# Moving one unit of work between two phases of a software pipeline, and four calls within its engine queues

## The chip, the cores and the metric

The kernel runs on one core of a Trainium2 chip. The metric is device time in microseconds of one launch. TensorE (PE) does matmuls and transposes, VectorE (DVE) elementwise work, ScalarE (ACT) activations and copies out of PSUM, SyncE (SP) issues the DMAs. Each engine runs its own queue in order; semaphores tie them together.

## The reference

Four graph layers run one after the other on `x` of (16 graphs, 512 nodes, 64 features) with one adjacency matrix per graph, each followed by a residual and a layer norm. Only the first is touched by the change:

```python
x = _layernorm(x + _L0(x, adj, mask))      # 0.25, 0.5 and 0.75 quantile of the neighbours, then an MLP
x = _layernorm(x + _L1(x, adj))            # normalised graph convolution
x = _layernorm(x + _L2(x, adj))            # batch norm, second graph convolution
x = _layernorm(x + _L3(x, adj))            # message MLP and a gated unit
# inside _L0, per graph:
neigh = (adj_ > 0) & ~eye
skip  = where(nb > 10, (nb + 1) // 2, 1)   # drop some neighbours of nodes with many
vals  = where(adj_d > 0, x, inf); s = sort(vals, axis=neighbours)
agg   = sum of weight * interpolated quantile of s, per node and feature
y     = relu((x + agg) @ W1 + b1) @ W2 + b2
```

## The kernel before

Sorting is done once, over all graphs. After that each graph's quantiles are found by counting: the 512 ranks of a feature lie in 16 groups, PE counts with matmuls how many neighbours of a node fall in each group (`chunk`, L554), DVE and ACT find the group, the bit in it and so an index, and then the value that belongs to the index is looked up.

The loop over the 16 graphs is unrolled and software-pipelined. In one period four graphs are in work: graph t (called b in `select`) has its group counts turned into indices; graph p = t + 1 has its adjacency made ready; graph l = t - 1 has its values looked up; graph d = t - 2 goes through the dense layers. A period has a phase `select`, with four tiles i of 128 nodes, and a phase `region`. Each engine has its own copy of both, with the order of calls written by hand.

The look-up of a graph is 48 **units**. A unit u is, in order: `spread` on PE (L567, two matmuls into the one broadcast bank of `bcast`), a `hot` tile on ACT (L1006), `lookup` on PE (L580, six matmuls), `value` on DVE (L1394, writes `prod`), and, in pairs after odd units, `total` on PE (L589). PE issues `spread` (u + 2) ahead of `lookup` (u). `spread` (u) waits until `hot` (u - 1) is made; `lookup` (u) waits for `hot` (u) and for `prod` (u - 2); `value` (u) waits for `lookup` (u) and for the `near` tile that SP's queue loads (`places`).

Which units run where is set by tables. `PLACES[i]` lists after which of ten places in tile i of `select` DVE runs a unit; `LEAD[i]` is the number of units before tile i; `AHEAD` and `SUM_AT` steer PE and ACT in `select`. `LATE = LEAD[4]` is the number of units in `select`, 24, and `STEP[n]` is the unit up to which each engine has run at step n of `region`: 24, 25, 26, 28, 29, 30, 32, 34, 36, 37, 38, 40, 42, 44, 46, 48.

Other names of the steps: `chunk` (b, i, n) writes ring bank n % 2 and waits for ACT's copy of chunk n - 2. `turn_idx` transposes nine index tiles into two halves of `bcast` (L650, L652), which ACT copies to `idx_t` and `idx_bt` (L1127); it waits for `idx_ready`, DVE's last step of `bits_next`. `count_neighbours` (L514) makes the neighbour counts; DVE's `middles` (first line L1348) reads them and tells `nb_read` and, at its end, `middle_ready`. `count_up` (L524) of row tile 1 waits for `nb_read`, those of tiles 2 and 3 for ACT's `apart_from` of 0 and 1. `apart_from` (L922) of row tile i waits for `middle_ready`, for `count_up` (i), and for DVE's `drop` (i - 2) (L1363), which reads the buffer it reuses. `dense_third` (L626), `gcn_middle`, `dense_last` belong to graph d. In the tail of the region DVE runs `bits_last`, a norm and `limits` between steps 12 and 13.

Of the kernel before, what the change touches and what calls it, by code (L numbers as in the profile page):

```python
# [35 lines left out]
DEEP = 4  # L36
HOT = 3
NEAR = 6
PLACES = ((6, 7, 8), (1, 4, 5, 6, 8, 9), (3, 4, 5, 6, 8, 9), (1, 3, 4, 5, 6, 7, 7, 8, 9))
LEAD = [sum(len(p) for p in PLACES[:i]) for i in range(NT + 1)]  # L40
AHEAD = (0, 0, 1, 3)
SUM_AT = (4, 5, 6, 4)
LATE = LEAD[NT]
STEP = [LATE + n for n in (0, 1, 2, 4, 5, 6, 8, 10, 12, 13, 14, 16, 18, 20, 22, 24)]
UNITS = K * GROUPS
TURNS = K + K // 2

# [63 lines left out]
def build(nc, x_in, adj_in, mask_in, w0a, b0a, w0b, b0b, k1, gamma, beta, w2, b2,  # L111
          w3a, b3a, w3b, b3b, w_ih, b_ih, w_hh, b_hh, out):
    ctx = ExitStack()
    with ctx:
# [338 lines left out]
        def _(pe):  # L453
# [43 lines left out]
            def units(l, n):  # L497

                while l is not None and issued[0] < n:
                    u = issued[0]  # L500
                    if u + 2 < UNITS:
                        spread(l, u + 2)
                    lookup(l, u)
                    if u % 2 and u >= 3:
                        total(l, u - 3)
                        total(l, u - 2)
                    issued[0] += 1
# [40 lines left out]
            def chunk(b, i, n):  # L548

                u = CW * i + n  # L550
                if u >= 2:
                    pe.wait_ge(S["cw_ev"], NT * CW * b + u - 1)
                for j in range(NT):
                    ins = mm(ring[u % 2][:, :], kept_t[:, j, P * i:P * i + P], member[:, j, n // 2, 512 * (n % 2):512 * (n % 2) + 512],  # L554
                             start=(j == 0), stop=(j == NT - 1))
                ins.then_inc(S["cw_ps"], 1)
# [85 lines left out]
            def turn_idx(b):  # L642

                pe.wait_ge(S["idx_ready"], b + 1)
                for u in range(TURNS):
                    if u >= 2:
                        pe.wait_ge(S["idxT_ev"], TURNS * b + u - 1)
                    for i in range(NT):
                        if u < K:
                            ins = tp(bcast[:, u % 2, :].bitcast(F16)[:, P * i:P * i + P], idx[:, i, u, :, :, :].rearrange("p b d e -> p (b d e)"), identh[:, :])  # L650
                        else:
                            ins = tp(bcast[:, u % 2, :].bitcast(BF16)[:, P * i:P * i + P], idx_b[:, i, P * (u - K):P * (u - K) + P], identb[:, :])  # L652
                    ins.then_inc(S["idxT_ps"], 1)

            def sum_first(b, i):

# [16 lines left out]
            def select(b, l):  # L673

                if l is not None:
                    spread(l, 0)
                    spread(l, 1)
                    units(l, 2)
                if not b:
                    for n in range(4):  # L680
                        chunk(b, 1, n)
                chunk(b, 1, 4)
                units(l, 3)
                chunk(b, 1, 5)
                sum_first(b, 0)
                sum_size(b, 0)
                chunk(b, 1, 6)
                units(l, LEAD[1] + 1)
                chunk(b, 1, 7)
                for i in range(1, NT):  # L690
                    for s in range(10):
                        if i + 1 < NT and s < CW:
                            chunk(b, i + 1, s)
                        units(l, min(LEAD[i] + AHEAD[i] + s, LEAD[i + 1]))
                        if s == SUM_AT[i] - 1:
                            sum_first(b, i)
                        if s == SUM_AT[i]:
                            sum_size(b, i)
                pe.wait_ge(S["cw_ev"], NT * CW * b + NT * CW)

            def region(t, p, l, d):
# [59 lines left out]
                    total(l, UNITS - 1)  # L761
                    gather(l)
                if p is not None:
                    chunk(p, 1, 0)
                    chunk(p, 1, 1)
                if t is not None:
                    turn_idx(t)
                if p is not None:
                    chunk(p, 1, 2)
                    chunk(p, 1, 3)  # L770
                if t is not None:
                    pe.wait_ge(S["idxT_ev"], TURNS * t + TURNS)
                issued[0] = 0

            turn_adj(0)
# [92 lines left out]
        def _(act):  # L868
# [126 lines left out]
            def units(l, n):  # L995

                while l is not None and spread_to[0] < min(n, UNITS):
                    spread(l, spread_to[0])
                    spread_to[0] += 1
# [69 lines left out]
            def region(t, p, l, d):  # L1069
# [20 lines left out]
                if p is not None:  # L1090
                    apart_from(p, 0)
                    apart_from(p, 1)
                units(l, STEP[8] + 2)
                if p is not None:
                    apart_from(p, 2)
                    apart_from(p, 3)
# [90 lines left out]
        def _(dve):  # L1187
# [210 lines left out]
            def units(l, n):  # L1398
                while l is not None and valued[0] < n:
                    value(l, valued[0])  # L1400
                    valued[0] += 1
# [244 lines left out]
            def region(t_of, p, l, d):  # L1646
# [18 lines left out]
                units(l, STEP[5])  # L1665
                if d is not None:
                    gcn_start(d)
                if p is not None:
                    middles(p)
                if t_of is not None:  # L1670
                    pop(wl, x2, x4, x8, t)
                if p is not None:
                    members(p, 1)
                units(l, STEP[6])
                if t_of is not None:
                    bits_second()
                units(l, STEP[7])
# [192 lines left out]
```

## Time and profile before

| | |
|---|---|
| time, median of three runs | 3704.5 us (3703.22 to 3705.9) |
| the profiled execution: its time, its span | 3705.9 us, 3704.1 us |
| DVE busy | 3181.8 us (86%) |
| PE busy, weight loads | 2640.1 us (71%), 1201.0 us |
| ACT busy | 1946.7 us (53%) |
| mean granted TensorE clock | 0.822 of full speed |

Busy shares are means over a sort (DVE alone, to about 600 us), the pipelined loop (about 600 to 3300 us) and the last two layers. Only the loop is touched. In a row of the timeline the first number is the start in us from the span's start, the second how long the group took, then engine, line, operation, output <- input, shape, the count of instructions, and in brackets how long the engine sat idle before it and what ended that.

### The profile page before, as it was taken

What the parts mean: (1) busy time and instruction counts of PE and PEld (TensorE: products, weight loads), DVE (VectorE), ACT (ScalarE), POOL (GpSimd) and SP (SyncE); (2) the same over time, 40 slices, a digit from 0 to 9 for tenths busy, and PEclk for the clock granted to TensorE, in tenths of its full rate; (3) what the DMA queues carried; (4) which work ended last, traced back from release to release, by engine and by line L of the source; (5) the groups of instructions that cost most, each with busy time, mean ns of one, the idle gap of its engine ahead of it and who ended that gap; (6) DMA issues with size and microseconds to landing.
All of it is one profiled execution on the core that took longest, in us unless ns stands there. A gap on an engine that the chain in (4) does not pass through costs nothing. (4 is left out here: it accounts for less than half of the span.)

```text
span 3704.1 us, 48769 instructions
## 1 busy us (share of the span) xinstructions
PE 2640.1 (71%) x17098; PEld 1201.0 (32%) x17098; DVE 3181.8 (86%) x5858; ACT 1946.7 (53%) x2672; POOL 8.0 (0%) x21
## 2 busy tenths in 40 slices
PE   0000144888888888888788888787888888887896
PEld 0000022333333333333333333333333333333665
DVE  8999989888988989898989898989898888855676
ACT  2114443656656565656565656565656666553232
POOL 0000000000000000000000000000000000000000
PEclk6555576988989988989898989898989889888777
DMA  1001000333232323232322323232322232332011
GB/s 37 0 0 57 6 0 21 54 53 54 43 55 44 57 39 58 41 57 41 57 40 55 44 53 60 35 60 38 57 49 53 47 55 42 43 63 44 33 34 34
DMA packets 242849, 158.50 MB, mean 43 GB/s; under 512 B 126504, under 2 KB 228026, under 8 KB 242362
## 3 DMA queue, kind: packets, MB, share of 16 engines
q1 hardware_dynamic: 238490, 154.49, 23.7%
q8 instruction: 130, 2.13, 0.2%
q10 hardware_dynamic: 4128, 1.05, 0.2%
q14 instruction: 101, 0.83, 0.1%
HBM read 40.14 MB, written 14.70 MB: 15 GB/s over the span
## 5 line engine op out<-in xcount | busy, mean ns | idle before, releaser
L1006 ACT ACTIVATE hot<-bcast,consts 128x1024 bf16<-128x1024 f32 x744 | 829.5, 1115 | 498.5 <-PE bcast L567 497.8
L580 PE MATMUL rows<-hot,table 128*64 128x512 bf16 x4608 | 734.9, 430 | 112.7 <-DVE prod L1394 110.3
L1394 DVE SCALAR_TENSOR_TENSOR prod<-near,consts,rows 128x512 f32<-128x512 bf16 x768 | 561.2, 744 | 263.6 <-PE rows L580 210.6
L554 PE MATMUL ring<-member,neigh_t 128*128 128x512 bf16 x2048 | 542.7, 405 | 75.6 <-ACT words L967 50.2
L589 PE MATMUL found_bank<-prod,consts 128*64 128x512 f32 x1536 | 428.9, 635 | 4.9 <-DVE prod L1394 4.9
L567 PE MATMUL bcast<-idx_t,consts 32*128 32x512 f16 x1488 | 317.2, 417 | 111.8 <-ACT hot L1006 110.7
L580 PEld LDWEIGHTS rows<-hot,table 128*64 128x64 bf16 x4608 | 226.8, 116 | 408.9 <-issue 300.7
L554 PEld LDWEIGHTS ring<-member,neigh_t 128*128 128x128 bf16 x2048 | 182.1, 102 | 422.4 <-issue 121.6
L492 PE MATMUL ring<-identb,adj_b 128*128 128x128 bf16 x256 | 35.4, 272 | 366.6 <-ACT adj_b L894 354.0
L567 PEld LDWEIGHTS bcast<-idx_t,consts 32*128 32x128 f16 x1488 | 73.0, 92 | 455.6 <-ACT hot L1006 302.1
L967 ACT ACTIVATE words<-ring 128x512 uint16<-128x512 f32 x256 | 146.8, 594 | 136.0 <-PE ring L554 135.5
L1453 DVE TENSOR_TENSOR picked<-picked 128x3072 uint16<-128x3072 uint16 (+2 forms) x192 | 208.5, 1086 | 1.7
L975 ACT ACTIVATE below<-cnt,edge 128x960 bf16<-128x960 f16 x192 | 205.8, 1089 | 1.6
L589 PEld LDWEIGHTS found_bank<-prod,consts 128*64 128x64 f32 x1536 | 124.0, 151 | 88.7 <-issue 32.7
L492 PEld LDWEIGHTS ring<-identb,adj_b 128*128 128x128 bf16 x256 | 21.5, 120 | 397.7 <-issue 338.4
L888 ACT ACTIVATE keys<-keys 128x1024 f32<-128x1024 f32 (+7 forms) x72 | 35.5, 540 | 210.5 <-DVE keys L1254 210.5
L967 ACT ACTIVATE late<-ring 128x512 bf16<-128x512 f32 x128 | 76.6, 600 | 110.9 <-PE ring L554 110.9
L935 ACT ACTIVATE swap<-swapped 128x2048 f16<-128x2048 uint8 (+8 forms) x45 | 73.8, 1643 | 109.2 <-DVE delta L1286 102.8
L1334 DVE TENSOR_TENSOR member<-words,shares 128x3072 bf16<-128x3072 bf16 x64 | 112.1, 1751 | 0.0
L1412 DVE TENSOR_TENSOR picked<-below,late 128x3072 uint16<-128x3072 bf16 x64 | 112.0, 1750 | 0.0
L1446 DVE TENSOR_TENSOR picked<-below,late 128x3072 uint16<-128x3072 bf16 x64 | 112.0, 1750 | 0.0
L1433 DVE TENSOR_TENSOR picked<-picked,first_at 128x2880 bf16<-128x2880 bf16 x64 | 106.1, 1658 | 2.2
(332 smaller groups left out, 4323.0 us busy)
## 6 DMA issues: line engine op xcount, KB each, us to landing
near<-idx_bt SPq DMA_DIRECT2D x768, 128.0 KB
late<-in_adj_dram SPq DMA_DIRECT2D x16, 1024.0 KB, 5.5
adjt_d<-late SPq DMA_DIRECT2D x16, 512.0 KB, 2.7
adj_l<-adjt_d SPq DMA_DIRECT2D x16, 512.0 KB, 6.0
adj_s<-adjt_d SPq DMA_DIRECT2D x16, 512.0 KB, 3.7
parts_d<-parts SPq DMA_DIRECT2D x6, 512.0 KB, 5.1
table<-parts_d SPq DMA_DIRECT2D x192, 16.0 KB, 2.2
out_dram<-x_all SPq DMA_DIRECT2D x4, 512.0 KB, 3.8
```

What stands on the lines that cost most here:

```text
L554: ins = mm(ring[u % 2][:, :], kept_t[:, j, P * i:P * i + P], member[:, j, n // 2, 512 * (n % 2):512 * (n % 2) + 512], start=(j == 0), stop ...
L567: ins = mm(to[:, h, :], sel_a[r:r + 32, at:at + P], idx_t[r:r + 32, k, :], start=True, stop=True, tile_position=(r, 0))
L580: ins = mm(rows[u % 2][C * h:C * h + C, :], table[:, s, GROUPS * h + g8, :], hot[:, u % HOT, h, :], start=(s == 0), stop=(s == 2))
L589: mm(found_bank[C * h:C * h + C, :], sum_to[:, g8, :], prod[:, u % DEEP, :], start=(u < 2), stop=(u == UNITS - 1), skip_group_check=True). ...
L967: run(dst, ring[u % 2][:, :], ACT.Copy).then_inc(S["cw_ev"], 1)
L975: ins = run(below[:, i % 2, k, 0:(G - 1) * C], cnt2[:, i % 2, 0:(G - 1) * C], ACT.Sigmoid, bias=edge[:, i, k:k + 1], scale=-STEEP)
L1006: run(hot[:, u % HOT].rearrange(flat), spread_bank(l, u)[0][:, 0:2, :].rearrange(flat), ACT.Relu, bias=eq_bias[:, :]).then_inc(S["hot_read ...
L1334: tt(member[:, j, 1:4, :].rearrange("p s (g c) -> p s g c", g=G), own[:, :, :].unsqueeze(1).to_broadcast([P, 3, G, C]), shares[:, :, j, :] ...
L1394: stt(out=prod[:, u % DEEP, :], in0=near[:, u % NEAR, :], scalar=iota_b[:, :], in1=rows[u % 2][:, :], op0=ALU.is_equal, op1=ALU.mult).then ...
L1412: did(tt(picked[:, w], below[:, i % 2], change[:, w, :].unsqueeze(1).to_broadcast([P, TAUS, G * C]), ALU.mult))
L1446: tt(picked[:, 2], below[:, i % 2], change[:, 2, :].unsqueeze(1).to_broadcast([P, TAUS, G * C]), ALU.mult).then_inc(S["mask_used"], 1)
L1453: then(tt(a[:, :, 0:n], a[:, :, 0:n], a[:, :, n:2 * n], ALU.bitwise_xor))
```

## The change

It puts one more unit into `select` (25 in place of 24): tile 0 gets a place 9 and tile 1 loses its place 1, so that DVE runs unit 3 earlier; tile 3 gets a place 2. `AHEAD[1]` goes to -1 and `units(l, LEAD[1] + 1)` to `LEAD[1]`, which leaves PE's and ACT's targets in tiles 0 to 2 the same numbers. `STEP[0]` to `STEP[12]` are one higher than before, 13 to 15 as before. At the end of a period PE runs all four chunks (1, 0..3) of graph p ahead of `turn_idx`. ACT runs `apart_from` 2 and 3 after `STEP[7] + 2` units, no longer after `STEP[8] + 2`. DVE runs `middles` after the units of `STEP[6]`, no longer before `pop` and `members` (1).

```diff
-PLACES = ((6, 7, 8), (1, 4, 5, 6, 8, 9), (3, 4, 5, 6, 8, 9), (1, 3, 4, 5, 6, 7, 7, 8, 9))
+PLACES = ((6, 7, 8, 9), (4, 5, 6, 8, 9), (3, 4, 5, 6, 8, 9), (1, 2, 3, 4, 5, 6, 7, 7, 8, 9))
 LEAD = [sum(len(p) for p in PLACES[:i]) for i in range(NT + 1)]
-AHEAD = (0, 0, 1, 3)
+AHEAD = (0, -1, 1, 3)
 SUM_AT = (4, 5, 6, 4)
 LATE = LEAD[NT]
-STEP = [LATE + n for n in (0, 1, 2, 4, 5, 6, 8, 10, 12, 13, 14, 16, 18, 20, 22, 24)]
+STEP = [LATE + n for n in (0, 1, 2, 4, 5, 6, 8, 10, 12, 13, 14, 16, 18, 19, 21, 23)]
@@ PE, turn_idx
                     ins.then_inc(S["idxT_ps"], 1)
+                pe.wait_ge(S["idxT_ev"], TURNS * b + TURNS)
@@ PE, select
                 chunk(b, 1, 6)
-                units(l, LEAD[1] + 1)
+                units(l, LEAD[1])
                 chunk(b, 1, 7)
@@ PE, region
                 if p is not None:
-                    chunk(p, 1, 0)
-                    chunk(p, 1, 1)
+                    for n in range(4):
+                        chunk(p, 1, n)
                 if t is not None:
                     turn_idx(t)
-                if p is not None:
-                    chunk(p, 1, 2)
-                    chunk(p, 1, 3)
-                if t is not None:
-                    pe.wait_ge(S["idxT_ev"], TURNS * t + TURNS)
                 issued[0] = 0
@@ ACT, region
                     apart_from(p, 0)
                     apart_from(p, 1)
-                units(l, STEP[8] + 2)
+                units(l, STEP[7] + 2)
                 if p is not None:
                     apart_from(p, 2)
                     apart_from(p, 3)
@@ DVE, region
                 if d is not None:
                     gcn_start(d)
-                if p is not None:
-                    middles(p)
                 if t_of is not None:
                     pop(wl, x2, x4, x8, t)
                 if p is not None:
                     members(p, 1)
                 units(l, STEP[6])
+                if p is not None:
+                    middles(p)
                 if t_of is not None:
                     bits_second()
```

## Rows read from the trace of the kernel before

**Rows 1.** Busy time by stretch: stretch, length, busy us of each engine, clock, DMA.
```profile
1200.00:2200.00 1000.00, 833.20 (x5389) 352.37 (x5389) 881.40 (x1683) 610.14 (x841) 0.00 (x0) 0.89 0.30 50
```
**Rows 2.** Instructions that write `x_now`, once per graph: ns, first and last start.
```profile
L1067 ACT ACTIVATE x_now<-x_all x15: 405/407/407, 724.8 to 3199.4; 128x256 f32<-128x256 f32 x15
```
**Rows 3.** Waits: who <- for whom, us in total, times, longest.
```profile
DVE prod L1394 <- PE rows L580: 210.6, 195, 3.4
```
**Rows 4.** Timeline of PE around the index transposes.
```profile
1511.29 1.90 PE L554 MATMUL ring<-member,neigh_t 128*128 128x512 bf16 x8
...
1520.57 3.62 PE L554 MATMUL ring<-member,neigh_t 128*128 128x512 bf16 x8
1524.12 0.43 PE L567 MATMUL bcast<-idx_t,consts 32*128 32x512 f16 x2
```
**Rows 5.** Timeline of ACT in the same stretch.
```profile
1514.88 1.07 ACT L967 ACTIVATE cnt<-ring 128x512 f16<-128x512 f32 x2
1515.83 2.18 ACT L1127 ACTIVATE idx_t<-bcast 128x512 f16<-128x512 f16 x4
...
1520.81 0.60 ACT L1127 ACTIVATE idx_bt<-bcast 128x512 bf16<-128x512 bf16 x1 [0.21 <-PE bcast L652]
```
**Rows 6.** Timeline of DVE, tiles 0 to 2 of `select`: an xor, units 3 and 8.
```profile
1534.08 0.55 DVE L1453 TENSOR_TENSOR picked<-picked 128x768 uint16<-128x768 uint16 x1
...
1539.09 0.75 DVE L1394 SCALAR_TENSOR_TENSOR prod<-near,consts,rows 128x512 f32<-128x512 bf16 x1 [0.98 <-PE rows L580]
...
1558.54 0.75 DVE L1394 SCALAR_TENSOR_TENSOR prod<-near,consts,rows 128x512 f32<-128x512 bf16 x1 [2.92 <-PE rows L580]
```
**Rows 7.** Timeline of PE, tile 3: a spread, lookup 16, and the totals after lookup 23.
```profile
1586.08 0.39 PE L567 MATMUL bcast<-idx_t,consts 32*128 32x512 f16 x2 [1.17 <-ACT hot L1006]
1586.39 0.84 PE L580 MATMUL rows<-hot,table 128*64 128x512 bf16 x6
...
1601.53 1.03 PE L589 MATMUL found_bank<-prod,consts 128*64 128x512 f32 x4
```
**Rows 8.** Timeline of DVE, units 23 and 24.
```profile
1601.92 0.75 DVE L1394 SCALAR_TENSOR_TENSOR prod<-near,consts,rows 128x512 f32<-128x512 bf16 x1 [0.38 <-PE rows L580]
...
1604.93 0.75 DVE L1394 SCALAR_TENSOR_TENSOR prod<-near,consts,rows 128x512 f32<-128x512 bf16 x1 [0.61 <-PE rows L580]
```
**Rows 9.** Timeline of DVE, region: `middles`, what follows it, and two pairs of units.
```profile
1630.33 0.16 DVE L1348 TENSOR_SCALAR small<-ring 128x4 f32<-128x4 f32 x1
...
1631.82 0.36 DVE L1483 TENSOR_SCALAR picked<-result 128x768 uint16<-128x768 uint16 x1
...
1638.33 1.40 DVE L1394 SCALAR_TENSOR_TENSOR prod<-near,consts,rows 128x512 f32<-128x512 bf16 x2
...
1642.08 1.41 DVE L1394 SCALAR_TENSOR_TENSOR prod<-near,consts,rows 128x512 f32<-128x512 bf16 x2
```
**Rows 10.** Timeline of PE in the same stretch: a lookup, both counts, `dense_third`.
```profile
1632.68 1.50 PE L580 MATMUL rows<-hot,table 128*64 128x512 bf16 x6
...
1635.82 1.77 PE L524 MATMUL ring<-consts,neigh_t 128*128 128x512 bf16 x8
1637.51 1.10 PE L626 MATMUL bcast<-k_s,sum_t 64*128 64x64 f32 x8
```
**Rows 11.** Timeline of ACT: a `hot` tile and `apart_from` 2 and 3.
```profile
1645.33 1.12 ACT L1006 ACTIVATE hot<-bcast,consts 128x1024 bf16<-128x1024 f32 x1 [0.49 <-PE bcast L567]
1646.38 1.35 ACT L922 ACTIVATE apart_of<-ring,small 128x512 f16<-128x512 f32 x2
```
**Rows 12.** Timeline of DVE in the tail: units 42 and 43, unit 45.
```profile
1673.12 1.41 DVE L1394 SCALAR_TENSOR_TENSOR prod<-near,consts,rows 128x512 f32<-128x512 bf16 x2
...
1677.23 0.75 DVE L1394 SCALAR_TENSOR_TENSOR prod<-near,consts,rows 128x512 f32<-128x512 bf16 x1 [1.12 <-PE rows L580]
```
**Rows 13.** Timeline of PE in the tail: lookup 44.
```profile
1674.02 1.14 PE L580 MATMUL rows<-hot,table 128*64 128x512 bf16 x6 [2.38 <-DVE prod L1394]
```
**Rows 14.** Busy time by stretch, as in rows 1; the clock is the third number from the end.
```profile
1654.00:1656.00 2.00, 2.00 (x12) 0.89 (x12) 1.92 (x5) 1.94 (x7) 0.00 (x0) 0.50 0.33 37
```

## The prediction

> **What bounds the kernel now.** I read the busy shares by stretch first. Over the steady part VectorE (DVE) is busy 881 of 1000 us [rows 1], and the copy into `x_now`, made once per graph, starts 15 times between 724.8 and 3199.4 us [rows 2]: a period of 2474.6 / 14 = 176.8 us. So DVE idles about 21 us of each period. The table of waits shows where most of that goes: 210.6 us over the whole run are waits of `value` (L1394) for the rows that TensorE (PE) looks up [rows 3], some 13 us per graph; the rest are gaps of small operations. I then followed one period (1510 to 1690 us) on DVE, PE and ScalarE (ACT) in the timeline. The pattern repeats in the other 13 periods within a few tenths, so one serves for all. What the reader is to see: DVE has no wait of size from 1605 to 1674 us, and there any stall put into its queue is paid in full; from the end of the index transposes (1521) to unit 8 (1558.5) the chain runs through PE and ACT and DVE waits; in the tail DVE waits again.
>
> I name units by number, and let l, p, d, t be the four graphs of a region.
>
> **Part A: chunks (1,2) and (1,3) ahead of `turn_idx`.** Before, chunks (1,0), (1,1) run at 1511.29, and the later two fill 3.62 us behind the last transposes, ahead of the first spread at 1524.12 [rows 4]. That looks like 3.6 us to win, as ACT has its last index copy done at 1520.81 + 0.60 = 1521.41 and then waits for the spread. But chunk (1,2) needs the ring bank that ACT frees with its two `cnt` copies, at 1514.88 to 1515.95, and the index copies begin at 1515.83, at once behind them [rows 5]. So the two chunks cannot fill the wait for DVE's indices: they start at 1515.5, and at the 0.95 us per chunk of 1511.29 (eight matmuls in 1.90) they end at 1517.3. The first group of transposes and its copy come behind: copying starts at about 1518.0 instead of 1515.83, lasts the same 5.58 us (1521.41 - 1515.83), ends at 1523.6, and the spread follows at 1523.8. Gain 0.3 us. If the chunks run at the 1.81 us each of 1520.57, they end at 1519.1 and the spread moves to about 1525.4: a loss of 1.3. I take -0.3; bounds -0.5 and +1.3.
>
> **Part B: unit 3 from tile 1 to the end of tile 0.** PE's order there is unchanged (with `AHEAD[1]` -1 on `LEAD[1]` 4 the targets are the same numbers, and so are ACT's). DVE comes to the new place behind the xor of 1534.08, at 1534.6, but row 3 has let it start only at 1539.09, where it already waited 0.98 [rows 6]. It now waits 4.4 us there, and the three operations that used to lie between come after it. This puts DVE about 1.5 us later through unit 7. At unit 8 it waited 2.92 us for PE [rows 6], and PE's queue in between needs nothing of DVE that is within 1.5 us of late. Cost 0; were that cover gone, 1.5.
>
> **Part C: unit 24 into tile 3.** `place(2)` asks for unit 16, whose lookup starts at 1586.39 and takes 0.84, behind a spread of 0.39 that waited for ACT [rows 7]. DVE gets to the new place ahead of it and waits; the rest of the tile closes up, and unit 24 again is set by PE: lookup 23 and its totals end at 1601.53 + 1.03 = 1602.56, then spread 0.39 and lookup 0.84, 1603.8, and unit 24 runs on DVE at about 1604.0 to 1604.7. Between units 23 and 24 DVE has 1604.93 - 0.61 - (1601.92 + 0.67) = 1.7 us of other work [rows 8], which now stands before unit 25. That unit ends at 1607.0, while unit 24 ended at 1605.6. So the region starts +1.4 us late, with one unit more done. Bounds: +0.7 (the unit's own time, no stall) and +2.2 (if the 1.5 us wait at unit 16 stands whole).
>
> From here each step N of the region stands before unit N + 1 as it stood before N, so I keep the old times as a frame and add the shift.
>
> **Part D: `middles` behind two units.** It tells `nb_read`, for which PE's `count_up` (1) waits. The old call begins at 1630.33. The new one begins behind the unit pair that starts at 1638.33, less the 1.5 us that `middles` itself took, from 1630.33 to 1631.82: the pair ends at 1638.15 and `nb_read` comes 0.3 later, 1638.45 [rows 9]. PE ran both counts at 1635.82 (1.77 us, so 0.9 for one) and `dense_third` (1.10) from 1637.51 [rows 10]; `count_up` (1) now starts at 1638.5 and ends at 1639.2, `dense_third` at 1640.3, spread and lookup 33 at 1641.5, its totals at 1642.5, spread and lookup 34 at about 1643.5. DVE ends unit 33 at 1642.75 and wants unit 34: a wait of about 0.9. `middles` frees no wait where it stood. Bounds 0 and +2.4 (all of PE's steps at the lower clock, whose lookup is the 1.50 of [rows 10]).
>
> **Part E: `apart_from` 2 and 3 two units earlier in ACT's queue.** `apart_from` (2) reuses a buffer that DVE's `drop` (0) must have read, and so waits for it. Before, ACT made two more `hot` tiles first, the second at 1645.33, and then both `apart_of` tiles at 1646.38 [rows 11], just as `drop` (0) ended. Now hot 37 is queued behind that wait. PE issues spread 38 before lookup 36, and the one broadcast bank makes spread 38 wait for hot 37. So DVE's unit 36, right behind `drop` (1), waits for this chain: `drop` (1) ends, `apart_from` (3) 0.65, hot 37 1.11, spread 0.39, lookup 0.84, and 0.2 to DVE: 3.2 us, of which unit 35 (0.67) covers some. Net +2.4, counting hand-overs. In exchange `drop` (2), which never waits, gets its input earlier, which is worth nothing. Bounds 0 and +3.5 (lookup at the lower clock and its queue).
>
> **Part F: one unit fewer between steps 12 and 13.** Before, DVE ran units 42 and 43 from 1673.12, and PE could start lookup 44 only at 1674.02, after 2.38 us of waiting for unit 42; unit 45 came at 1677.23, after two waits, 4.1 us behind the first of the pair [rows 12, 13]. Now unit 42 is done before the long stretch of `bits_last`, norm and `limits`, so lookup 44 lies under them, and only lookup 45 waits for unit 43: unit 45 comes 0.67 + 0.1 + 1.1 + 0.2 = 2.1 us behind unit 43's start. Gain 2.0, for DVE and for the chunks that PE has queued behind. Bounds -0.7 and -2.5. Two short waits of 0.2 to 0.3 us further up are taken in by the lateness, -0.2.
>
> **Sum.** Per period -0.3 + 0 + 1.4 + 0.9 + 2.4 - 2.0 - 0.2 = +2.2 us. Graphs 1 to 14 have it whole: +30.8. Graph 15 has only part C and some of F, about +1. Together +32. Against the profiled execution (span 3704.1, its own time 3705.9) this is 3738; against the median 3704.5, which is 1.4 us below that execution, 3736.5 us.
>
> **The SP queue.** `places` now runs to 25 before the hold for `mask_used`, so one more `near` DMA goes ahead of `load_adj`. It waits for unit 18, which is done before the tile's mask is read; nothing moves.
>
> **Rivals.**
> *The clock tips over.* The granted clock is at the lower level, 1.2 GHz, from 1654 to 1656, after PE waited [rows 14], and the chunks take 3.62 us at 1520.57 for the 1.90 of 1511.29 [rows 4]. The new waits of PE in parts D and E could put lookups, totals and `dense_last` at that level, and part A's chunks too. Prices: A +1.3, D +2.4, E +3.0, so C and F bring the period to +4.5 or so: 14 x 4.5 = +63, 3768 us. For it: PE's wait in E is close to 3 us by the chain above. Against it: PE comes out of it into 2 us of dense work that is off DVE's path. The Trainium skill ("TensorE: Matmul & The Clock Gate", HAM oscillation) warns that bursts parted by waits start cold each time; by that rule the new waits would cost more than their length. The stretch at 1654 agrees.
>
> *The stalls of D and E are swallowed and it gets faster.* If D and E together cost less than 1.1 us, the tail wins. With both at 0 and A at -0.5 the period is -0.5 + 1.4 - 2.0 - 0.2 = -1.3, or -17 us in all: 3687. For it: PE idles much in the region. Against it: DVE has no slack between 1642 and 1673, and the order of ACT's queue leaves no way round.
>
> *Only E's stall is hidden*, for example because ACT gets its `apart_from` in before hot 37 is missed: -0.2 per period, 3702, no change.
>
> **How the numbers follow.** Less than 0.2% (7 us) cannot be told from no change here. The sum as worked out (3715 to 3755): 0.57. The clock rival (above 3755): 0.17. No change: 0.12. Faster: 0.14. So slower has 0.74. The range leaves out the faster case and the top of the clock rival: 3697 to 3772. The likeliest case's own range is 3715 to 3755.
>
> **What the new profile would show.** A: chunks of L554 before the transposes, spread 0 within 0.5 us of where it was relative to the `cnt` copies. B: a wait of some 4 us at unit 3, and 1.5 instead of 2.9 at unit 8. C: a wait of about 1.5 at unit 16. D: PE waiting for DVE at L524. E: ACT waiting for DVE at L922, and units 34 and 36 of DVE waiting about 0.9 and 2.4 us. F: no wait at unit 44. I am wrong if unit 36 does not wait, or if the tail closes up by more than 2 us.

## The result, and the profile after

The changed kernel takes 3792.4 us (3790.0 to 3795.8, four runs) against 3703.9 of the kernel before beside it: a ratio of 1.0242, interval 1.0228 to 1.0255, 88.5 us slower. Forecast were 3736.5 us and a range to 3772: the direction is right and the size is not, by a factor of 2.7, and the time lies outside the range. Lines and periods below are of one profiled execution of each kernel, that of the changed one with a span of 3797.5 us for 3704.1 before.

The page's first part, of the changed kernel, and its busy time by stretch (columns as in [rows 1]):

```profile
span 3797.5 us, 48756 instructions
PE 2679.9 (71%) x17098; PEld 1215.5 (32%) x17098; DVE 3181.0 (84%) x5858; ACT 1942.2 (51%) x2672; POOL 8.0 (0%) x21
...
1200.00:2200.00 1000.00, 824.63 (x5175) 347.49 (x5174) 849.91 (x1588) 593.41 (x817) 0.00 (x0) 0.88 0.29 48
```

VectorE's busy time has not moved (3181.8 before), so all that was lost is waiting: it is busy 850 of 1000 us where it was 881 [rows 1]. TensorE's busy time grew by 40 us with the same 17098 matmuls: some of them ran at a lower clock. The lines of the kernel have moved up by four on ACT and DVE (L1394 is now L1390).

The copy into `x_now`, as in [rows 2], and two lines of the table of waits, as in [rows 3]:

```profile
L1063 ACT ACTIVATE x_now<-x_all x15: 405/407/408, 724.2 to 3290.8; 128x256 f32<-128x256 f32 x15
```

```profile
DVE prod L1390 <- PE rows L580: 258.9, 165, 4.2
...
PE ring L524 <- DVEq L1209: 52.4, 16, 5.2
```

The period is 2566.6 / 14 = 183.3 us, 6.6 more than before; 14 x 6.57 = 92 us is nearly the whole loss between the two profiled executions (93.4 us). VectorE's waits for looked-up rows grew from 210.6 to 258.9 us, and TensorE now waits 52.4 us for VectorE at `count_up` (L524), which was 1.3 us before.

Where within the period? I took the mean start of each unit on DVE over eleven full periods (those of graphs l = 3 to 13), counted from the last step of `bits_next`, and the difference to the same in the kernel before; from unit 25 to 43 unit u stands against unit u - 1 of before. The growth of that lateness over each stretch:

| stretch | part | forecast | measured |
|---|---|---|---|
| end of `bits_next` to unit 8 | A, B | -0.3 | +1.2 |
| unit 8 to 25 | C | +1.4 | +1.8 |
| unit 25 to 34 | D | +0.9 | +3.7 |
| unit 34 to 36 | E | +2.4 | +2.9 |
| unit 36 to 43 | small waits | -0.2 | -0.7 |
| unit 43 to the end of `bits_next` | F | -2.0 | -2.1 |
| period | | +2.2 | +6.8 |

The 6.57 above is a little less because its 14 periods include the first and the last, which lost less.

**Part D.** PE of the changed kernel from `count_up` (0) to lookup 34, one period:

```profile
1848.06 0.72 PE L524 MATMUL ring<-consts,neigh_t 128*128 128x512 bf16 x4
1852.25 0.72 PE L524 MATMUL ring<-consts,neigh_t 128*128 128x512 bf16 x4 [3.47 <-DVEq L1209]
1852.90 1.77 PE L626 MATMUL bcast<-k_s,sum_t 64*128 64x64 f32 x8
...
1855.14 1.50 PE L580 MATMUL rows<-hot,table 128*64 128x512 bf16 x6
1856.42 1.92 PE L589 MATMUL found_bank<-prod,consts 128*64 128x512 f32 x4
...
1858.81 1.40 PE L580 MATMUL rows<-hot,table 128*64 128x512 bf16 x6
```

Busy time and clock in the wait and behind it, and DVE's two units:

```profile
1850.00:1852.00 2.00, 0.00 (x0) 0.00 (x0) 2.00 (x5) 0.00 (x0) 0.00 (x0) 1.00 0.21 32
1854.00:1856.00 2.00, 2.00 (x11) 0.96 (x12) 1.68 (x4) 1.37 (x3) 0.00 (x0) 0.50 0.44 67
```

```profile
1856.86 0.75 DVE L1390 SCALAR_TENSOR_TENSOR prod<-near,consts,rows 128x512 f32<-128x512 bf16 x1 [1.11 <-PE rows L580]
1860.32 0.75 DVE L1390 SCALAR_TENSOR_TENSOR prod<-near,consts,rows 128x512 f32<-128x512 bf16 x1 [2.72 <-PE rows L580]
```

The reader is to see the order first: it is the one forecast, `count_up` (1) waits for `nb_read`. But the wait is 3.47 us and not 1.8, partly since PE came to it at the full clock; and behind it the clock is 0.50, 1.2 GHz, where it had been 1.00 through the wait. (Alone, part D makes a wait of 2.4 to 3.0 us, so PE's faster approach is only part of the difference.) `dense_third` takes 1.77 us in place of 1.10 [rows 10], the totals 1.92 in place of 1.03 [rows 7], both lookups 1.4 to 1.5 in place of 0.84. DVE waits 1.11 + 2.72 us at units 33 and 34, forecast 0.9.

**Part E.** ACT, PE and DVE of the same period, at `apart_from` 2 and 3, hot 37, spread 38 and unit 36:

```profile
1863.96 1.35 ACT L918 ACTIVATE apart_of<-ring,small 128x512 f16<-128x512 f32 x2 [3.93 <-DVE adj_b L1359]
1865.21 1.11 ACT L1002 ACTIVATE hot<-bcast,consts 128x1024 bf16<-128x1024 f32 x1
```

```profile
1866.37 0.39 PE L567 MATMUL bcast<-idx_t,consts 32*128 32x512 f16 x2 [3.02 <-ACT hot L1002]
1866.69 1.44 PE L580 MATMUL rows<-hot,table 128*64 128x512 bf16 x6
```

```profile
1868.22 0.75 DVE L1390 SCALAR_TENSOR_TENSOR prod<-near,consts,rows 128x512 f32<-128x512 bf16 x1 [3.04 <-issue]
```

That is the chain of the forecast link by link. Only its lookup is slower, 1.44 us, again behind a wait of PE; in the next period it takes 0.84 us behind a wait of 2.80, and unit 36 waits 2.45 us.

**Parts A, B, C.** The periods of the changed kernel are of two kinds: from the fifth to the thirteenth they take 182.5 and 186.1 us in turn, where those of the kernel before lie between 177.0 and 178.1. PE's chunks (1,2) and (1,3) after the wait for ACT, in a long period and in the short one behind it:

```profile
1726.72 3.50 PE L554 MATMUL ring<-member,neigh_t 128*128 128x512 bf16 x8 [2.32 <-ACT cnt L963]
...
1912.13 1.90 PE L554 MATMUL ring<-member,neigh_t 128*128 128x512 bf16 x8 [2.32 <-ACT cnt L963]
```

DVE at the size pick of tile 0 in the same two periods:

```profile
1735.01 1.66 DVE L1438 TENSOR_TENSOR picked<-below,words 128x2880 f16<-128x2880 bf16 x1 [3.16 <-PE bcast L652]
...
1918.74 1.66 DVE L1438 TENSOR_TENSOR picked<-below,words 128x2880 f16<-128x2880 bf16 x1 [0.75 <-PE bcast L652]
```

DVE at unit 3 and at unit 16 of the long one:

```profile
1751.08 0.75 DVE L1390 SCALAR_TENSOR_TENSOR prod<-near,consts,rows 128x512 f32<-128x512 bf16 x1 [4.19 <-PE rows L580]
...
1799.68 0.75 DVE L1390 SCALAR_TENSOR_TENSOR prod<-near,consts,rows 128x512 f32<-128x512 bf16 x1 [1.40 <-PE rows L580]
```

In eight of the thirteen periods of l = 2 to 14 the two chunks take 3.2 to 3.6 us for eight matmuls, the lower rate of [rows 4], and in five they take 1.90, behind the same wait of 2.32 us. From the fifth period on, where the two kinds take turns, the first spread comes about 1.6 us later than before in a long period and 0.8 us earlier in a short one, and unit 8 comes 2.4 and 0.2 us later: the +1.2 of the table is a mean that neither kind has. The forecast has no wait of DVE for the transposes at the size pick, and the kernel before has none there; it is 3.16 us in the long period and 0.75 in the short one. Whether unit 8 is late by way of it is not shown. The waits at units 3 (4.2 forecast as 4.4) and 16 (1.4, as 1.5) are as forecast, and the wait at unit 8 shrank from 2.9 to 1.8, where 1.5 was forecast.

### The profile page after: what moved, and what is told of

The parts are those of the page before. It is cut to its first block and busy times, and to the rows that moved or that the text cites. A ratio compares the mean times of both kernels' runs of the same rounds, so it can differ in the third digit from the quotient of the medians.

```text
span 3797.5 us, 48756 instructions
## 1 busy us (share of the span) xinstructions
PE 2679.9 (71%) x17098; PEld 1215.5 (32%) x17098; DVE 3181.0 (84%) x5858; ACT 1942.2 (51%) x2672; POOL 8.0 (0%) x21
## 5 line engine op out<-in xcount | busy, mean ns | idle before, releaser
L1390 DVE SCALAR_TENSOR_TENSOR prod<-near,consts,rows 128x512 f32<-128x512 bf16 x768 | 564.8, 745 | 361.5 <-PE rows L580 258.9
L589 PE MATMUL found_bank<-prod,consts 128*64 128x512 f32 x1536 | 465.4, 683 | 4.0 <-DVE prod L1390 4.0
L589 PEld LDWEIGHTS found_bank<-prod,consts 128*64 128x64 f32 x1536 | 131.6, 157 | 90.4 <-issue 40.0
L1438 DVE TENSOR_TENSOR picked<-below,words 128x2880 f16<-128x2880 bf16 x64 | 105.9, 1655 | 27.5 <-PE bcast L652 25.7
L963 ACT ACTIVATE cnt<-ring 128x512 f16<-128x512 f32 x128 | 72.9, 595 | 97.7 <-PE ring L554 97.6
L918 ACT ACTIVATE apart_of<-ring,small 128x512 f16<-128x512 f32 x64 | 41.8, 685 | 145.0 <-DVEq L1209 84.2
```

The source lines that it names most:

```text
L589: mm(found_bank[C * h:C * h + C, :], sum_to[:, g8, :], prod[:, u % DEEP, :], start=(u < 2), stop=(u == UNITS - 1), skip_group_check=True). ...
L963: run(dst, ring[u % 2][:, :], ACT.Copy).then_inc(S["cw_ev"], 1)
L1390: stt(out=prod[:, u % DEEP, :], in0=near[:, u % NEAR, :], scalar=iota_b[:, :], in1=rows[u % 2][:, :], op0=ALU.is_equal, op1=ALU.mult).then ...
L1438: tt(picked[:, 0].bitcast(F16)[:, :, 0:last], below[:, i % 2, :, 0:last], sizes.unsqueeze(1).to_broadcast([P, TAUS, last]), ALU.mult).then ...
```

## The experiments

Each is the kernel before or the changed kernel with one or more of the parts; "period" is from the copies into `x_now`, 176.76 us before. The ratio is to the kernel before, with its interval.

| kernel | median us | ratio | period, against before |
|---|---|---|---|
| changed kernel (A, tables, D, E) | 3792.4 | 1.0242 (1.0228 to 1.0255) | +6.57 |
| d_only | 3753.2 | 1.0130 (1.0114 to 1.0147) | +3.41 |
| e_only | 3742.6 | 1.0101 (1.0084 to 1.0118) | +2.50 |
| a_only | 3704.4 | 1.0003 (0.9993 to 1.0013) | 0.0 |
| bcf_only, the tables | 3701.5 | 1.0006 (0.9992 to 1.0019) | -0.7 |
| d_fill | 3709.9 | 1.0006 (0.9996 to 1.0015) | 0.0 |
| d_swap | 3705.4 | 0.9996 (0.9986 to 1.0006) | -0.1 |
| e_four | 3702.0 | 0.9986 (0.9976 to 0.9995) | -0.4 |
| f_in_region | 3728.5 | 1.0049 (1.0033 to 1.0066) | +1.5 |
| fill_only | 3700.2 | 0.9985 (0.9974 to 0.9995) | +0.2 |
| bcf_e_four | 3715.3 | 1.0027 (1.0016 to 1.0038) | -0.2 |
| all_swap | 3796.5 | 1.0244 (1.0227 to 1.0261) | +6.1 |
| mended | 3728.3 | 1.0070 (1.0057 to 1.0084) | +1.5 |
| all_but_d | 3766.3 | 1.0160 (1.0143 to 1.0177) | +3.7 |
| all_but_de | 3741.3 | 1.0083 (1.0058 to 1.0109) | +2.5 |
| all_four | 3754.2 | 1.0127 (1.0104 to 1.0149) | +3.2 |
| all_fill | 3772.9 | 1.0174 (1.0157 to 1.0191) | +4.7 |
| all_but_a | 3803.3 | 1.0270 (1.0253 to 1.0288) | +6.8 |
| de_turn_fill | 3717.4 | 1.0040 (1.0028 to 1.0051) | +0.7 |

The period is that of one profiled execution, the median that of all; the two differ by 11 us in bcf_e_four, by 7 in the changed kernel, fill_only and all_but_d, and by less elsewhere. The kernel before was run again beside each group and its median lay between 3703.5 and 3708.0, so I compare kernels of different groups by their ratios, times 3704 us.

### Each part alone

Part D alone:

```diff
-                if p is not None:
-                    middles(p)
                 ...
                 units(l, STEP[6])
+                if p is not None:
+                    middles(p)
```

> The kernel before with part D alone (middles behind the units of step 6). The prediction priced it at +0.9 us per period (+13 us in all, 3717). The trace of the changed kernel shows a wait of 3.5 us of TensorE for nb_read, the lower clock behind it and 3.7 us of lateness on VectorE. Theory 1 (the clock tips over behind the longer wait): +3 to +4 us per period, 42 to 56 us in all, 3746 to 3760, with the lookups after count_up at 1.5 us in place of 0.84. Rival (the wait is mostly due to the other parts, which shift the units): +13 us, lookups there at 0.84 us.

It costs 49.7 us, on the lines of the clock theory; in twelve periods the wait is 2.4 to 3.0 us, and the first lookup behind it takes 1.50 us in eleven of them. PE, from `count_up` (1) on:

```profile
1838.55 1.25 PE L524 MATMUL ring<-consts,neigh_t 128*128 128x512 bf16 x4 [2.61 <-DVEq L1213]
1839.72 1.97 PE L626 MATMUL bcast<-k_s,sum_t 64*128 64x64 f32 x8
...
1842.16 1.50 PE L580 MATMUL rows<-hot,table 128*64 128x512 bf16 x6
```

Part E alone:

```diff
                     apart_from(p, 1)
-                units(l, STEP[8] + 2)
+                units(l, STEP[7] + 2)
```

> The kernel before with part E alone (apart_from 2 and 3 two units earlier in ScalarE's queue). The theory of the prediction (the hot tile behind the wait for drop 0 and 1 holds a spread and so a lookup): +2.4 us per period, and the changed kernel's trace shows 2.5 to 3.1 at that unit: +34 to +43 us, 3738 to 3747. Rival (hidden once D is gone): within 5 us of before.

39.2 us, 2.8 per period: the forecast's +2.4 holds nearly. ACT, with the wait for `drop` and the hot tile behind it:

```profile
1661.30 1.35 ACT L922 ACTIVATE apart_of<-ring,small 128x512 f16<-128x512 f32 x2 [4.84 <-DVE adj_b L1363]
1662.55 1.10 ACT L1006 ACTIVATE hot<-bcast,consts 128x1024 bf16<-128x1024 f32 x1
```

Part A alone and the tables alone are these hunks of the change:

```diff
-                    chunk(p, 1, 0)
-                    chunk(p, 1, 1)
+                    for n in range(4):
+                        chunk(p, 1, n)
...
-                    chunk(p, 1, 2)
-                    chunk(p, 1, 3)
```

```diff
-PLACES = ((6, 7, 8), (1, 4, 5, 6, 8, 9), (3, 4, 5, 6, 8, 9), (1, 3, 4, 5, 6, 7, 7, 8, 9))
+PLACES = ((6, 7, 8, 9), (4, 5, 6, 8, 9), (3, 4, 5, 6, 8, 9), (1, 2, 3, 4, 5, 6, 7, 7, 8, 9))
...
-                units(l, LEAD[1] + 1)
+                units(l, LEAD[1])
```

> The kernel before with part A alone (all four chunks ahead of the transposes). Theory 1: the chunks run at the lower clock behind the wait for ScalarE's copies, the transposes come 2.2 us later and nothing is won: +0.5 to +1.5 us per period, 3712 to 3726. Rival, the prediction's part A at the full clock: -0.3 us per period, 3700.

> The kernel before with the tables alone (unit 3 into tile 0, one unit from the region's steps 12 to 13 into tile 3). By the prediction's parts B, C and F: 0 + 1.4 - 2.0 - 0.2 = -0.8 us per period, 3693. By the changed kernel's trace: +1.6 for the tile, -2.1 to -2.8 in the region, so -0.5 to -1.2, 3687 to 3698. Rival (the gain in the tail is only time that parts D and E had lost before it): 0 to +1.6 per period, 3704 to 3727.

Neither can be told from no change; the runs of the tables alone scatter from 3697 to 3718 us, so that their median is below the kernel before and their ratio above it. A's rival, the forecast's own term, did better than the theory drawn from the changed kernel's trace: alone, its chunks run at the full clock in every period, and ACT starts the index copies 3.27 us behind the start of `keep_sum`, as in the short periods of the changed kernel, where it is 4.96 us in the long ones and 1.43 in the kernel before. PE of a_only at chunks (1,2) and (1,3):

```profile
1692.61 1.90 PE L554 MATMUL ring<-member,neigh_t 128*128 128x512 bf16 x8 [2.32 <-ACT cnt L963]
```

The tables alone have one more wait, which the forecast does not have: DVE waits for PE at unit 34, and 0.8 us of the table's +3.7 in part D's stretch stand here and in all_but_d as well, without part D:

```profile
1812.45 0.75 DVE L1394 SCALAR_TENSOR_TENSOR prod<-near,consts,rows 128x512 f32<-128x512 bf16 x1 [0.87 <-PE rows L580]
```

The four parts alone add to 49.7 + 39.2 + 0.9 - 2.0 = 87.8 us, and the change costs 88.5. That looks like proof that they are independent; the later runs show it is not.

### What of D is the clock

d_fill puts matmuls that nobody reads into the wait, d_swap puts `dense_third` there (the diffs leave out the tests that graph d exists):

```diff
 count_up(p, 0)
+pe.wait_ge(S["x1T_ev"], d + 1)
+for _ in range(12):
+    mm(dense_bank[:, :], identb[:, :], neigh_t[:, 0, :], start=True, stop=True)
 count_up(p, 1)
```

> Part D alone, with twelve more matmuls of 512 columns on TensorE between count_up 0 and count_up 1, into the dense bank, which dense_third overwrites (2.6 us of work at 0.215 us each, in a wait of some 3 us). They change no result. Theory 1 (the lower clock behind the wait is most of part D's 49.7 us): the lookups behind come at 0.84 us again and 2 to 2.8 us per period come back, so 3714 to 3726. Rival (the order of the calls alone costs the time, the clock is a bystander): 3750 or more, as the matmuls can only add work.

```diff
 count_up(p, 0)
+dense_third(d)
 count_up(p, 1)
-dense_third(d)
```

> Part D alone, with TensorE running dense_third between count_up 0 and count_up 1, inside the wait for nb_read. It takes 1.1 to 1.8 us from behind the wait and shortens TensorE's idle time by as much. Theory 1: if the remaining gap of about 2.4 us still tips the clock, 1.8 us per period come back (3728); if it doesn't, 3 us or more (3705 to 3712). Rival (dense_third is not on the way to VectorE's unit 33): 3750.

d_swap brings all of D's 50 us back, d_fill 46. PE of d_swap and of d_fill at the same place:

```profile
1815.09 1.10 PE L626 MATMUL bcast<-k_s,sum_t 64*128 64x64 f32 x8
1817.80 0.72 PE L524 MATMUL ring<-consts,neigh_t 128*128 128x512 bf16 x4 [1.60 <-DVEq L1214]
...
1818.77 0.84 PE L580 MATMUL rows<-hot,table 128*64 128x512 bf16 x6
```

```profile
1814.36 2.75 PE L729 MATMUL bcast<-neigh_t,identb 128*128 128x512 bf16 x12
1817.17 0.72 PE L524 MATMUL ring<-consts,neigh_t 128*128 128x512 bf16 x4
...
1819.17 0.84 PE L580 MATMUL rows<-hot,table 128*64 128x512 bf16 x6
```

`middles` is as late as in d_only, `nb_read` too; extra work on PE made the kernel faster by 46 us (1.0130 to 1.0006), because the lookups behind it take 0.84 us, in d_fill in all of twelve periods and in d_swap in six. So the order of the calls costs next to nothing (the lateness over D's stretch is 0.6 us in d_fill, near the forecast's own term of 0.9, and later waits take it in), and the rest was the clock.

The control, the same matmuls with `middles` in its old place:

> Control: the kernel before, middles where it was, with the same twelve extra matmuls between the counts. There is no wait for them to fill. Theory 1: they add 2.6 to 5.2 us of work in front of a lookup that VectorE wants soon, so 3715 to 3750, and the cure in d_fill came from the wait they filled. Rival (extra matmuls lift the clock for the rest of the region and win something by themselves): below 3704.

The expectation missed: 2.7 us of work for nothing did not cost anything, and 0.15% may even have been won. PE's time at this place is free as long as no clock is lost, so the cure in d_fill is not proven to be special to D's wait by this control; d_swap, which adds no work, and d_fill's lookups at 0.84 us carry the verdict.

### What of E is the wait

```diff
-apart_of = sb("apart_of", [P, 2, N], F16)
+apart_of = sb("apart_of", [P, NT, N], F16)
-wait(act, S["drop_ready"], NT * b + i - 1)
+wait(act, S["drop_ready"], NT * b + i - NT + 1)
```

with index i for i % 2 on both sides.

> Part E alone, with four buffers for apart_of in place of two, so that apart_from 2 need not wait for drop 0 and goes straight behind the hot tile in front of it. Theory (E's 39.2 us are the wait for drop 0, with a hot tile queued behind it): the 39 us go away, 3703 to 3710; 0.65 us of each apart_from before the hot tile may be left, up to 3718. Rival (ScalarE's order itself costs, whatever it waits for, or the earlier drops disturb VectorE): 3735 to 3745.

The 39 us are gone. ACT, the second pair of `apart_of` and the hot tile: the wait is for PE's count now, 1.17 us, and not for VectorE's `drop`:

```profile
1820.38 1.26 ACT L922 ACTIVATE apart_of<-ring,small 128x512 f16<-128x512 f32 x2 [1.17 <-PE ring L524]
1821.53 1.11 ACT L1006 ACTIVATE hot<-bcast,consts 128x1024 bf16<-128x1024 f32 x1
```

How much of the 39 us is the lower clock behind the wait was not separated: in e_only the lookup behind it takes 1.50 us in nine of twelve periods and 0.84 to 0.85 in three.

### A gain that did not come

```diff
-STEP = [LATE + n for n in (0, 1, 2, 4, 5, 6, 8, 10, 12, 13, 14, 16, 18, 20, 22, 24)]
+STEP = [LATE + n for n in (0, 1, 2, 4, 5, 6, 8, 10, 12, 13, 14, 16, 19, 20, 22, 24)]
```

> The kernel before with STEP[12] one higher (19 in place of 18) and nothing else: one unit fewer between steps 12 and 13, one more between 11 and 12, the phase select untouched. Theory (the tail's gain is VectorE's unit 42 being done before bits_last and limits, so that lookup 44 lies under them): -1.0 to -1.5 us per period, 3683 to 3690, faster than both. Rival (the gain comes from moving a unit out of the region, not within it, or the wait comes back at the unit that is added): 3700 to 3706.

A miss, and instructive. F does what it should: unit 45's lateness falls by 1.3 us against unit 43's. But unit 42 waits 0.4, and between `bits_next` and unit 8, where nothing was changed, 1.6 us are lost in the mean. They lie in some of the periods: where PE's chunks (0,1) and (0,2), in the tail ahead, run at the lower clock (2.9 to 3.3 us in seven of thirteen periods), unit 8 is 1.6 to 2.8 us late, and where they take 1.90, as in every period of the kernel before, it is 0.5 to 0.9 us late.

The two small gains put together:

> The kernel before with the tables of the change, part E, and four buffers for apart_of: the pieces that measured a small gain together. If they add (-2 and -5.6 us): 3695 to 3699, faster than both kernels by 0.15 to 0.25%. Rival (gains of this size come and go with the places where the clock falls): 3700 to 3712.

It came out slower, 0.27%. No version that I ran is shown to beat the kernel before by more than 0.15%.

### The repairs in the changed kernel

all_swap is the changed kernel with d_swap's edit, all_four with e_four's, mended with both, all_fill with d_fill's.

> The changed kernel with dense_third between count_up 0 and count_up 1 on TensorE, inside the wait for nb_read. Theory 1 (the lower clock behind that wait is part D's whole cost, in the changed kernel as alone): part D's 49.7 us go, 3738 to 3748. Rival (with part C's extra unit the wait is longer, 3.5 us in place of 2.8, so one us of work in it doesn't keep the clock): 3775 to 3790.

Nothing came back. D's stretch did shrink, from 3.7 to 1.2 us, but PE in the period above shows that the lower clock is still there:

```profile
1845.88 0.72 PE L524 MATMUL ring<-consts,neigh_t 128*128 128x512 bf16 x4 [2.42 <-DVEq L1210]
...
1846.84 1.50 PE L580 MATMUL rows<-hot,table 128*64 128x512 bf16 x6
1848.13 1.92 PE L589 MATMUL found_bank<-prod,consts 128*64 128x512 f32 x4
...
1857.40 0.60 PE L567 MATMUL bcast<-idx_t,consts 32*128 32x512 f16 x2 [3.01 <-ACT hot L1003]
1857.93 1.50 PE L580 MATMUL rows<-hot,table 128*64 128x512 bf16 x6
```

The shorter wait of 2.42 us still ended in the lower clock, the stretch of E grew from 2.9 to 3.4 us, and that of A and B from 1.2 to 2.6: from the fifth period on chunks (1,2) and (1,3) run at the lower clock in every period, not in every second one, and the periods take 184.3 to 184.6 us.

> The changed kernel with dense_third between the counts and four buffers for apart_of. Theory (parts add: D's cost goes with the wait, E's with the buffers, A is 0 and the tables -2): 3696 to 3706, so no slower than before. Rival (the parts need each other's slack, or all_swap's wait still tips the clock): 3720 or more.

> The changed kernel with four buffers for apart_of, which takes away part E's wait and leaves its order. Theory 1 (the parts add): 39 us less than the changed kernel, 3750 to 3757. Rival (the freed time is lost to the clock elsewhere): 3770 or more.

> The changed kernel with twelve extra matmuls of 512 columns in TensorE's wait for nb_read. Theory 1 (the clock behind that wait is D's cost in the changed kernel too; all_swap's one us of work was too little there): 3740 to 3755, with the lookups after the counts at 0.84 us. Rival (the time comes back elsewhere): 3775 to 3800.

all_four gets 43 us back, as E alone would say. all_fill gets 25 back, half of what was expected, though its D stretch is down to 0.7 us and its lookups are at 0.84; its stretch of A and B is 2.0 us, with the chunks at the lower clock in eight of thirteen periods. mended missed its expectation and is still 26 us slower than before, time that no part costs alone. E's stretch is 0 there, but PE still waits 2.2 to 2.5 us for `nb_read`, and D's stretch is 1.2 us. The rest is in some of the periods, in the end every second one: seven of thirteen are as long as in the kernel before (177.2 to 177.6 us), six are 3.5 us longer or more. PE of a long period of mended, at lookup 45, chunks (0,1) and (0,2), and chunks (1,2) and (1,3), and then of the short one behind it:

```profile
1678.22 1.50 PE L580 MATMUL rows<-hot,table 128*64 128x512 bf16 x6 [2.34 <-DVE prod L1391]
...
1681.36 3.15 PE L554 MATMUL ring<-member,neigh_t 128*128 128x512 bf16 x8
...
1697.24 3.31 PE L554 MATMUL ring<-member,neigh_t 128*128 128x512 bf16 x8 [2.32 <-ACT cnt L964]
...
1859.71 0.84 PE L580 MATMUL rows<-hot,table 128*64 128x512 bf16 x6 [2.33 <-DVE prod L1391]
...
1861.35 1.90 PE L554 MATMUL ring<-member,neigh_t 128*128 128x512 bf16 x8
...
1875.99 1.90 PE L554 MATMUL ring<-member,neigh_t 128*128 128x512 bf16 x8 [2.32 <-ACT cnt L964]
```

Unit 8 is 3.2 to 3.3 us late in the long periods and 0.4 to 0.7 us early in the short ones. These are the same calls behind the same waits to 0.01 us, at two clocks: the trace shows where mended's time goes, and not why the clock falls in one period and stays in the next.

all_but_d has `middles` back in its place, all_but_de `apart_from` too:

> The changed kernel with middles back in its old place. Theory 1 (the parts add): 49 to 50 us less than the changed kernel, 3740 to 3746. Rival (as in all_swap, the lower clock only turns up elsewhere and the sum stays): 3770 to 3795.

> The changed kernel with D and E both taken back: the tables and the chunks ahead of the transposes are left. Theory 1 (the parts add: +0.9 and -2.0): 3700 to 3706. Rival (A's turn costs when the tables shift the region): 3715 or more.

Taking parts back from the changed kernel gives D 30 us (between the two expectations) and E another 29, and leaves 31 us for the chunks and the tables together, each of which is nothing alone: that expectation missed. In all_but_de the stretch to unit 8 is late by 2.2 us, and the chunks run at the lower clock in ten of thirteen periods. The last two runs asked about that, all_but_a with the chunks back around the transposes, de_turn_fill with this in all_but_de:

> The changed kernel with the chunks back in their old places around the transposes. Theory 1 (the chunks ahead of the transposes run at the lower clock once the other parts have moved the tail, and hold the transposes): 15 to 35 us less than the changed kernel, 3757 to 3777. Rival (A costs nothing, as alone): 3785 to 3795.

> all_but_de (tables and chunks) with ten extra matmuls of 512 columns in TensorE's wait of 2.3 us ahead of chunk (1,2), written to a free bank. Theory 1 (the interaction of 33 us is the clock at the chunks): the index copies start 3.3 us after keep_sum in place of 4.5, and the time falls by 15 to 35 us, to 3706 to 3726. Rival (the chunks' place costs at any clock, or the tail ahead of them is what costs): 3735 to 3745.

```diff
 for n in range(4):
+    if n == 2 and l is not None:
+        for _ in range(10):
+            mm(rows[0][:, :], identb[:, :], kept_t[:, 0, :], start=True, stop=True)
     chunk(p, 1, n)
```

PE at chunks (1,2), (1,3), first all_but_de, then de_turn_fill with its extra matmuls:

```profile
1707.83 3.35 PE L554 MATMUL ring<-member,neigh_t 128*128 128x512 bf16 x8 [2.33 <-ACT cnt L963]
```

```profile
1694.56 2.32 PE L768 MATMUL rows<-neigh_t,identb 128*128 128x512 bf16 x10
1697.04 1.90 PE L554 MATMUL ring<-member,neigh_t 128*128 128x512 bf16 x7 [0.17 <-ACT cnt L966]
```

Ten matmuls that nobody reads win 16 of the 31 us by the ratios (24 by the medians), and the index copies start 3.27 us behind the start of `keep_sum` in every period, where the mean was 4.53. So half or more of that interaction is the clock at the chunks. all_but_a missed: without A the changed kernel is 10 us slower still. In this company A is a small help, though the table above has +1.2 where -0.3 was forecast for its stretch.

## Why the prediction was wrong

**The step that failed is part D's term**, +0.9 us per period. Alone part D costs 3.55 (49.7 / 14), and in the changed kernel its stretch shows +3.7, of which 2.9 are its own: the other 0.8 stand there with the tables alone, at unit 34, a wait that the sum has nowhere. The place, the cause and the direction were right; `dense_third`, two lookups and the totals were priced at 1.10, 0.84 and 1.03 us, the full clock, though they come directly behind a wait that the term itself had just made. They took 1.77, 1.4 to 1.5 and 1.92. The bound of +2.4 for the lower clock was too low as well: the forecast counted the wait from the half-clock stretch of the kernel before ([rows 10]) as 1.8 us, and it was 2.4 to 3.0 alone and 3.5 in the changed kernel. D's error is 2.0 to 2.7 us a period by these figures, 28 to 37 of the 56 us missed; the run without D gives less, 30 us for D where 13 were forecast.

**Part A** had the sign wrong in the changed kernel, and alone no gain can be told from no change. The alternative, chunks at the lower clock and a loss of 1.3, stood in the text as a bound. The mean of +1.2 to unit 8 is near it by luck: it is +2.4 where the chunks run at the lower clock and +0.2 where they don't. What the bound priced, the first spread, came 1.6 us later in those periods. That the clock at the chunks costs is shown by de_turn_fill.

**Parts B, C, E and F** came out nearly as worked: the waits at units 3, 8 and 16 within 0.4 us, E +2.9 for +2.4 (and the chain link for link), F -2.1 for -2.0. C was 0.4 more.

**The rivals.** The clock rival was the true case, and it was given 0.17 against 0.57. It named D, E and A, and its sum is wrong: its own prices are 1.3 + 2.4 + 3.0 + 1.4 - 2.0 - 0.2 = +5.9 a period and not +4.5, so 3704.5 + 14 x 5.9 + 1 = 3788 us and not 3768. That is 4 us from the measured time, in part by luck, as D is too low in it and the wait at unit 34 is missing; and it lies above the stated range, which the wrong sum hid. What spoke for this rival was in the profile: [rows 4] and [rows 14] are both lower clocks behind a wait of PE. The argument against it, that PE comes out of the wait into dense work off DVE's path, was false for D: that dense work was exactly what DVE waited for. The rule that I cited beside it, of the Trainium skill ("TensorE: Matmul & The Clock Gate", HAM oscillation), is that bursts parted by waits start cold. Behind D's wait the trace of the changed kernel agrees in all of twelve periods (lookups of 1.50 us, and of 0.84 in d_fill); behind the wait of 2.32 us ahead of chunk (1,2) it agrees in eight periods of thirteen.

**The sum.** Adding the parts worked for the parts alone (87.8 for 88.5) and by luck: taken back from the changed kernel the same parts are worth 30 (D), 29 (E after D) and 31 us (A and tables). What stays open: why the clock falls at the chunks of one period and stays up in the next, which is where the traces of mended (26 us) and f_in_region (1.6 us a period ahead of unit 8) show their loss. I did not fill the waits there, so that the clock is the cause of those two is read from the traces and not tested.

## What to carry to other kernels

When a change makes an engine wait, price the work behind the wait too, at the lower clock if it is TensorE, and ask first whether that work is what the bounding engine waits for. A wait can be cured without being removed: real work moved into it (d_swap, 50 us), or matmuls that nobody reads (d_fill, 46 us); but in the changed kernel the first brought nothing back and the second 25 us, as the clock then fell more often elsewhere. A second buffer can be worth more than an order of calls: four `apart_of` tiles made E's order free. Parts that add up when measured alone are not thereby independent; take them back from the whole as well. And look at every period of a loop before you take a mean: a mean of +1.2 us was +2.4 and +0.2 in turn.

## What the runs showed of the hardware that was not expected

- Extra matmuls can be free or better: fill_only ran twelve of them per period, 2.75 us of PE work where d_fill's trace shows them, at a ratio of 0.9985 (0.9974 to 0.9995).
- Whether the clock falls behind a wait cannot be read off the wait's length alone: ahead of chunk (1,2) the same wait of 2.32 us ended in chunks at 3.50 us for eight in one period of the changed kernel and at 1.90 in the next, and in mended lookup 45 took 1.50 us behind a wait of 2.34 and 0.84 behind one of 2.33. In d_swap the lookup took 0.84 us behind waits of 1.60 and 2.03, and 1.50 behind five of 1.38 to 1.39.
- A loop of equal periods can fall into two kinds that take turns: 182.5 and 186.1 us in the changed kernel, 177.5 and 180.9 in mended, 184.3 alone in all_swap.
- Two edits with no effect alone cost 0.83% together (a_only 1.0003, bcf_only 1.0006, all_but_de 1.0083).
